# Tanh in blocks of four rows in the last round, and expert tiles placed by another count in the last three rounds

**Trace summary.** How to read it: one execution, slowest core, us unless ns; L and a number is a source line. 1 busy time by engine, 2 the same in 40 slices (tenths; PEclk the granted TensorE clock), 3 DMA queues, 4 the chain that set the end, 5 groups by cost and what they waited for, 6 DMA issues and landing times.

```text
span 1463.6 us, 25616 instructions
## 1 busy us (share of the span) xinstructions
PE 1221.3 (83%) x8562; PEld 768.9 (53%) x8562; DVE 988.1 (68%) x2395; ACT 1033.4 (71%) x1750; POOL 204.2 (14%) x202
## 2 busy tenths in 40 slices
PE   5577777799888888988879888876679899899997
PEld 2356555454544445545445443331235567789996
DVE  3579998879999979999997998856541104511111
ACT  0223432499999979999979999999899996223331
POOL 1010111101011010110101102100330101322222
PEclk9578988799999989999998999887779999999998
DMA  6970000000000000000000000007223334466662
GB/s 211 347 219 1 0 0 0 0 1 4 1 4 3 0 12 1 2 2 0 2 6 7 3 1 3 3 1 298 101 74 122 97 105 124 146 186 177 177 181 66
DMA packets 49508, 98.41 MB, mean 67 GB/s; under 512 B 6920, under 2 KB 39304, under 8 KB 42760
## 3 DMA queue, kind: packets, MB, share of 16 engines
q1 hardware_dynamic: 40680, 88.17, 17.8%
q0 software_dynamic: 7152, 8.53, 3.4%
q10 hardware_dynamic: 1584, 0.53, 0.2%
HBM read 67.74 MB, written 30.28 MB: 67 GB/s over the span
## 4 chain that ended last, share of the span: by engine, by line
PE 34%; DVE 30%; ACT 22%; issue 9%; POOL 2%; DMA 1%; ACTq 1%; DVEq 0%; SPq 0%; POOLq 0%
ACT arena L681 18%; PE pa L1954 8%; PE pf L1974 7%; PE pr L1756 5%; PE pf L1701 2%; DVE arena L1120 2%; DVE arena L1133 2%; DVE arena L1078 2%; PE pf L1742 2%; DVE arena L942 2%; PE pf L1719 2%; DVE arena L1109 2%; PE pa L1645 1%; DVE arena L1082 1%; DVE arena L1135 1%
## 5 line engine op out<-in xcount | busy, mean ns | idle before, releaser
L681 ACT ACTIVATE arena<-arena 128x512 f32<-128x512 f32 x1248 | 775.8, 716 | 47.3 <-PE pr L1756 24.4
L1756 PE MATMUL pr<-arena 128*32 128x512 f32 x2496 | 354.0, 655 | 68.9 <-ACT arena L681 64.5
L1756 PEld LDWEIGHTS pr<-arena 128*32 128x32 f32 x2496 | 64.1, 113 | 245.0 <-ACT arena L681 170.2
L765 ACT ACTIVATE arena<-pa,arena 128x128 f32<-128x128 f32 x312 | 87.8, 377 | 137.2 <-PE pa L1954 136.7
L1954 PE MATMUL pa<-arena 128*128 128x128 f32 x1248 | 151.3, 280 | 12.6 <-ACT arena L765 8.8
L1954 PEld LDWEIGHTS pa<-arena 128*128 128x128 f32 x1248 | 148.8, 197 | 22.7 <-issue 16.7
L1974 PE MATMUL pf<-arena 128*128 x624 | 144.0, 383 | 0.7 <-issue 0.7
L1974 PEld LDWEIGHTS pf<-arena 128*128 128x128 f32 x624 | 116.4, 191 | 23.3 <-issue 7.7
L1495 DVE TENSOR_SCALAR arena<-arena 128x1 int32<-128x1 f32 x39 | 6.0, 154 | 149.4 <-PE pf L1941 149.4
L1509 DVE TENSOR_TENSOR arena<-pf,arena 128x256 f32<-128x256 f32 x39 | 16.6, 425 | 125.4 <-PE pf L1974 118.6
L587 POOL DMA_INDIRECT out<-arena x39 | 60.8, 1558 | 278.3 <-DVE arena L1511 263.2
(11 more groups left out here) (276 smaller groups left out, 1827.1 us busy)
## 6 DMA issues: line engine op xcount, KB each, us to landing
arena<-in_w SPq DMA_DIRECT2D x47, 1024.0 KB, 13.2
rows_d<-arena SPq DMA_DIRECT2D x1, 17028.0 KB, 60.9
arena<-rows_d SPq DMA_DIRECT2D x39, 132.0 KB
arena<-in_x SPq DMA_DIRECT2D x2, 1024.0 KB, 12.4
rho_d<-arena SPq DMA_DIRECT2D x64, 20.0 KB
arena<-rho_d SPq DMA_DIRECT2D x4, 320.0 KB, 3.4
arena<-in_mask SPq DMA_DIRECT2D x2, 616.0 KB, 9.8
arena<-in_w_up_t SPq DMA_DIRECT2D x1, 1024.0 KB, 9.8
```

The costliest lines, as they stand in the source:

```text
L681: nc.scalar.activation(ring[:, k % RING, :], feat_t[:, u, c, :], ACT.Tanh, bias=col).then_inc(h_ready, 1)
L765: v = nc.scalar.activation(hid_t[m % 2][:, n], hid_acc[:, n], ACT.Gelu_apprx_tanh, bias=bias_up[:, bass.ds(e * FC + f, 1)])
L1756: v = mm(pr[32 * j:32 * j + 32, :], window[:, c, 31 - r:63 - r], ring[:, kk % RING, :], start=r == 0 and c == 0, stop=last)
```

**Old kernel.**

| what | value |
|---|---|
| time, median of 3 runs | 1467.82 us |
| time of the profiled execution | 1465.36 us |
| its span in the trace | 1463.6 us |
| ScalarE busy | 1033.4 us (71%) |
| TensorE matmul busy | 1221.3 us (83%) |
| VectorE busy | 988.1 us (68%) |
| tanh rows, whole kernel | 1248 activations, 775.8 us |
| gelu, whole kernel | 312 activations, 87.8 us |
| ScalarE's tanh line in the chain that ended last | 18% of the span |

**Reference program.**

```python
def _L1_xattn_ref(features, masks, textual_features, q_masks, Ws, W, w, b, Wcw, bcw, Wcb, bcb):
    txt_proj = jnp.einsum('btd,de->bte', textual_features, Ws)
    feat_proj = jnp.einsum('bfd,de->bfe', features, W)
    h = jnp.tanh(txt_proj[:, None, :, :] + feat_proj[:, :, None, :] + b[None, None, :, :][..., 0, :])
    rho = jnp.einsum('bftd,d->bft', h, w[:, 0])
    ...
def _L1_ffn_ref(x, router_w, w1, b1, w2, b2):
    ...
    for e in range(E):
        h = new_gelu(x_flat @ w1[e].T + b1[e])
        out_e = h @ w2[e].T + b2[e]
        output = output + cw[:, e:e + 1] * out_e
```

**Change tried.** In round 3 of the last unit the sum feat_t + txt_bias is written into the ring by VectorE, row by row, and ScalarE applies tanh in place to a block of four rows (three in two of the 20 blocks) in one activation without a bias. The ring serves there as three blocks of four slots. The expert tiles of rounds 1, 2 and 3 are now two, four and three instead of one, four and four, with the first tile's row transposes, first product and gelu earlier in round 1. In rounds 2 and 3 the gelu stands, in ScalarE's order, at the row after which TensorE comes to the next `up`. VectorE's order of its tile work, group 1's routing and the copies of rounds follows.

```diff
-        EARLY = 9
-        ROUND_AT = [0, 4, 8]
+        ROUND_AT = [0, 5, 8]
+        WIDE = [(k, c, r, len([j for rr, cc, j in ORDER if (rr, cc) == (r, c)])) for k, r, c in
+                ((i, r, c) for i, (r, c, j) in enumerate(ORDER) if j == 0)]
+        def wide_slot(q):
+            return 4 * (q % 3)
...
+            def wide_rows(q0, q1):
+                for q in range(q0, q1):
+                    act.wait_ge(sums_ready, q + 1)
+                    h = ring[:, wide_slot(q):wide_slot(q) + WIDE[q][3], :]
+                    nc.scalar.activation(h, h, ACT.Tanh).then_inc(h_ready, WIDE[q][3])
...
-            tanh_rows(L, 1, 24, 52)
+            tanh_rows(L, 1, 24, 54)
             picks_exp_of(1)
-            tanh_rows(L, 1, 52, 68)
+            tanh_rows(L, 1, 54, 60)
             gelu(0)
-            tanh_rows(L, 1, 68, ROUND)
-            for it in range(2, IT):
-                tanh_rows(L, it, 0, 14)
-                for k in range(4):
-                    gelu(4 * it - 7 + k)
-                    tanh_rows(L, it, 18 * k + 14, min(18 * k + 32, ROUND))
+            tanh_rows(L, 1, 60, 76)
+            gelu(1)
+            tanh_rows(L, 1, 76, ROUND)
+            tanh_rows(L, 2, 0, 8)
+            for k in range(4):
+                gelu(k + 2)
+                tanh_rows(L, 2, 20 * k + 8, min(20 * k + 28, ROUND))
+            wide_rows(0, 2)
+            gelu(6)
+            wide_rows(2, 8)
+            gelu(7)
+            wide_rows(8, 14)
+            gelu(8)
+            wide_rows(14, len(WIDE))
...
+            def wide_sums(q0, q1):
+                n0 = (UNITS * IT - 1) * ROUND
+                for q in range(q0, q1):
+                    k, c, r, n = WIDE[q]
+                    if q < 3:
+                        dve.wait_ge(h_used, n0 + 4 * q + 4)
+                    else:
+                        dve.wait_ge(h_used, n0 + RING + WIDE[q - 3][0] + WIDE[q - 3][3])
+                    for j in range(n):
+                        tt = (IT - 1) * TI + (L * NTU // NTB * M + 4 * r + j)
+                        v = nc.vector.tensor_scalar(ring[:, wide_slot(q) + j, :], feat_t[:, L, c, :], txt_bias[:, c, tt:tt + 1], None, ALU.add)
+                    v.then_inc(sums_ready, 1)
...
-            route_picks(1)
-            route_gates(1)
-            route_places(1)
             dve.wait_ge(bias_y_in, 16)
             dve.wait_ge(tiles_ready, 1)
             take_rows(0)
+            route_picks(1)
+            route_gates(1)
             take_rows(1)
+            route_places(1)
+            take_rows(2)
+            take_y(0)
+            rho_round(L, 1)
+            take_rows(3)
+            take_y(1)
             lay_tiles(1)
...
+            take_rows(7)
+            wide_sums(0, 2)
+            rho_round(L, 2)
+            wide_sums(2, 3)
+            take_y(5)
+            wide_sums(3, 5)
+            take_rows(8)
+            wide_sums(5, 8)
+            take_y(6)
+            wide_sums(8, 11)
+            take_rows(9)
+            wide_sums(11, 14)
+            take_y(7)
+            wide_sums(14, 17)
+            take_rows(10)
+            wide_sums(17, len(WIDE))
+            rho_round(L, 3)
+            take_y(8)
...
-            tanh_rows(L, 1, 36, 44)
+            tanh_rows(L, 1, 36, 40)
+            turn_rows(0)
+            tanh_rows(L, 1, 40, 44)
             router(1)
-            tanh_rows(L, 1, 44, 52)
-            ranks(1)
-            tanh_rows(L, 1, 52, 60)
+            tanh_rows(L, 1, 44, 48)
             pe.wait_ge(experts_in, 16 * E)
-            turn_rows(0)
             up(0)
             turn_rows(1)
-            tanh_rows(L, 1, 60, ROUND)
+            tanh_rows(L, 1, 48, 56)
+            ranks(1)
+            tanh_rows(L, 1, 56, 64)
             up_next(0)
+            tanh_rows(L, 1, 64, 72)
             down(0)
...
+            tanh_rows(L, 1, 72, ROUND)
+            up_next(1)
+            down(1)
+            for k in range(4):
+                m = k + 2
+                a = 20 * k
+                tanh_rows(L, 2, a, a + 8)
+                up_next(m)
+                tanh_rows(L, 2, a + 8, min(a + 16, ROUND))
+                if k == 3:
+                    tanh_rows(L, 2, a + 16, ROUND)
+                down(m)
+                if k < 3:
+                    tanh_rows(L, 2, a + 16, a + 20)
+            for k in range(3):
+                m = k + 6
+                a = 24 * k
+                tanh_rows(L, 3, a, a + 8)
+                up_next(m)
+                tanh_rows(L, 3, a + 8, a + 20 if k < 2 else ROUND)
+                down(m)
+                if k < 2:
+                    tanh_rows(L, 3, a + 20, a + 24)
```

More of the change, by code:

```diff
@@ L329, in build @@
         h_ready = sem("h_ready")
+        sums_ready = sem("sums_ready")
         h_used = sem("h_used")
@@ L1534, in _ @@
             take_rows(0)
+            route_picks(1)
+            route_gates(1)
             take_rows(1)
+            route_places(1)
[4 more added lines that the diff above has]
+            take_y(1)
             lay_tiles(1)
[L1537 to L1540, removed]
+            for m in range(2, 5):
                 take_rows(m + 2)
[L1542 to L1545, removed]
                 take_y(m)
+            take_rows(7)
[16 more added lines that the diff above has]
+            take_y(8)
             take_rows(11)
@@ L1745, in tanh_rows @@
             def tanh_rows(u, it, k0, k1):
+                wide = isinstance(u, int) and isinstance(it, int) and u * IT + it == UNITS * IT - 1
                 n0 = (it + u * IT) * ROUND
@@ L1755, in tanh_rows @@
                         last = c == DC - 1 and 4 * (r + 1) + j >= TI
-                        v = mm(pr[32 * j:32 * j + 32, :], window[:, c, 31 - r:63 - r], ring[:, kk % RING, :],
+                        slot = kk % RING
+                        if wide:
+                            q = WIDE.index(next(w for w in WIDE if w[0] <= kk < w[0] + w[3]))
+                            slot = wide_slot(q) + kk - WIDE[q][0]
+                        v = mm(pr[32 * j:32 * j + 32, :], window[:, c, 31 - r:63 - r], ring[:, slot, :],
                                start=r == 0 and c == 0, stop=last)
```

**Predicted.** ScalarE was taken to set the pace through round 3, which would take about 44.5 us, 12 us shorter; with waits lost around the moved gelu the sum was 13 to 14 us less: 1454 us expected, between 1448 and 1463.

**Outcome.** The kernel now needs 0.75% less time.

The kernel after takes 1455.43 us (median of 1455.30, 1455.43 and 1459.08) against 1467.82 us: a ratio of 0.9925, 95% interval 0.9909 to 0.9942.

The account below looks back on a forecast made before the run.

Parts of the forecast that it names:

- ScalarE sets the pace, so its round counts: Rounds 1 to 3: ScalarE is busy 39.49 of 40 us; its round 3 goes from 56.6 to about 44.5 us.
- Four rows in one activation at 1.82 instead of 2.48 us: Round 3 on ScalarE: one 2,048-column activation takes about 1.82 us when calls overlap, against 2.48 us for four rows.
- A sum takes about 0.41 us in a series: Round 3 on VectorE: a 512-column sum takes an estimated 0.49 us, some 0.41 in a series, 1.7 us for four.
- the way to the other side: Round 3: sums at 1 ns per column make VectorE the bound at 57 us, kernel near 1471 us; slower 0.06.
- Waits of the loop, 2.5 us: Round 3's three-slot loop: 2.5 us for the start and stretches with TensorE in expert tiles or VectorE in tile rows.
- less than 35 us of work: Round 3 on TensorE: its own work was claimed to stay below 35 us.
- The moved gelu costs nothing in round 1: Round 1 on ScalarE: the ninth gelu costs 2 us, but the first gelu should lose its 2.05 us wait.
- A few smaller waits may go: Named beside the gelu moved into round 1: a few smaller waits may vanish; no size given.
- What follows only starts earlier: Behind round 3: the later work only starts earlier; no separate size given.

**Why the prediction was right, and where its terms were off.**

The main cause of the 12.4 us is that ScalarE, which set the pace, finished the last tanh round in 45.4 us instead of 58.1; the two rounds ahead of it changed by 0.4 us. Taken one step after the other, the new places of expert tiles and gelus alone brought the round to 53.8 us (4.4 less), VectorE's sums with tanh still row by row to 47.7 (6.0 less, since ScalarE no longer reads a bias operand), and four rows in one activation to 45.4 (2.3 less).

**ScalarE sets the pace, so its round counts: right.** The prediction gave the round 56.6 us before (its terms add up to 56.8) and 44.5 after, 12 us less; the trace has 58.1 and 45.4, 12.7 less. Both forecasts were low, by 1.5 and 0.9 us, and that they nearly cancel is luck. Before, ScalarE idled for 2.0 us of the round waiting for ring slots, most of it ahead of the window of 40 us that the prediction read; after, the waits for sums were 1.1 us more than it allowed. TensorE, at the full granted clock in the window, followed: from the exponential of group 1's attention, which lies early in the last round but two, to that of group 2's, behind the last round, the kernel became 11.5 us shorter.

**Four rows in one activation at 1.82 instead of 2.48 us: the size was right, and there are two causes.** The prediction took the two times from two rows, one with a bias read per partition and one without, and laid the difference to the block. The change does both at once, so the time could not show the mistake. (A biased row follows the one before after 0.612 us; the prediction's 0.62 divides by 18 a time that holds the last row's end.) In the kernel after a block follows a block after 1.81 us (0.452 us per row, from 0.612). With VectorE's sums but tanh still row by row a row took 0.520 us, and round 3 took 47.7 us against 53.8 with biased rows at the same places: 6.0 us of the gain are the missing bias operand. Putting a wait in front of each of those rows left them at 0.520 us, and giving biased rows one wait for four left them at 0.612 us: the waits cost nothing. Tanh in place, the third difference, takes as long for 2,048 columns without a bias as tanh from another buffer (3.71 and 3.72 us for two). The block itself saves another 0.068 us per row, 5.3 us for 78, of which only 2.3 arrive (45.4 against 47.7 us), mainly because the waits for sums grow from 0.9 to 3.6 us once ScalarE is faster.

The Trainium skill, ScalarE: Activation LUTs, "What ACT_TABLE_LOAD costs", gives an activation 186 ns + 0.833 ns per column, 93 ns more for each operand read per partition, and an overlap of 93 ns between neighbours. The traces agree for tanh rows of 512 columns: by it they would follow each other after an estimated 0.520 us without and 0.613 us with a bias, measured 0.520 and 0.612.

**A sum takes about 0.41 us in a series: right**, 0.40 measured, with a mean of 0.483 us for one against the estimated 0.49. So the way to the other side, sums at twice that price with VectorE as the bound, did not come.

**Waits of the loop, 2.5 us: too small.** They were 3.6 us, in four pieces. The three blocks of the ring do not cover an expert product on TensorE and the sums behind it: the longest wait, 1.53 us, began when TensorE had just come back from such a product of 4.0 us, and the next sums were still to be written. With VectorE's sums left out round 3 took 42.6 us, so VectorE's step costs 2.8 us of it. In that run ScalarE waited 0.71 us for TensorE, so TensorE, to which the prediction gave less than 35 us of work, did not set the pace; how long its work alone takes no run shows.

**The moved gelu costs nothing in round 1: right.** The prediction set 2 us for it against a wait of 2.05 us that the first gelu would lose. The wait is gone, and from the exponential of group 1's attention to the last round it took 106.9 us with six gelus, 106.5 with five. "A few smaller waits may go" did not come true there: the waits of 1.88 and 0.51 us behind it gave way to four of 0.43 to 0.83 us. But round 3 gained what the prediction did not list: its ring waits of 1.53 and 0.51 us went. Before, TensorE stood idle for 3.10 us for a gelu that came late in ScalarE's order, then took 5.40 us at a mean granted clock of 0.69 for a product that takes 3.84 us at 1.00 without such a wait, and the ring filled up meanwhile; with the gelu at TensorE's row this is gone. So the placement alone shortened that round by 4.4 us, and the kernel by 2 us (0.3 to 3.7). With the tiles as before, but the gelus of the last round at TensorE's rows and the blocks in, TensorE did not wait there either, so this hangs on the gelu's row and not on the moved tile.

**What follows only starts earlier: nearly.** From the exponential of group 1's attention to the end of the round ScalarE took 12.3 us less, but the span of the profiled execution shrank by 10.1 us only (its time by 9.9). That exponential itself came 0.45 us later. Behind the round 0.8 us went where the gelu of tile 10 waited 5.50 us for TensorE's product instead of 4.68: ScalarE had become faster than what it waits for next. And 1.0 us went in the last group of experts, where TensorE waited 2.98 us for its first rows to land instead of 0.74 and then 0.95 us for VectorE instead of 2.17. That end took 230.1 us before, 231.1 after and up to 233.7 in the traces of six other kernels with the same work in it, 2.5 us apart in two that differ in the last round's waits alone, so the 1.0 us can be spread; one trace of each kernel does not show whether the change has a part in it, and why the end spreads was not tested. That the medians differ by 12.4 us, as much as ScalarE's own stretch, is therefore partly chance.

**What to carry to other kernels.**

An activation with a bias read per partition is dearer than one without (0.092 us at 512 columns), so where ScalarE sets the pace and an idle engine can add the bias, the sum is worth moving even before any calls are merged. When a saving is read from two rows of a profile, look at all in which their instructions differ, operands too, not only at the size. When a third engine joins a ring, compare its lead with the longest absence of its reader plus the writer's step: here 5.56 us stood against 6.8, and part of the gain came back as waits (a longer ring was not run). Where one engine's order holds a step that another engine waits for, put it where the other comes to it: here TensorE's wait of 3.10 us went with it, and ScalarE's of 2.0 for ring slots.

**What the runs showed of the hardware.**

The bias operand costs an activation of 512 columns 0.092 us of 0.612 (by exclusion of the waits and of tanh in place), and a wait that is already met in front of each costs nothing that can be seen (12.48 and 12.47 us for 24 rows). The matrix product of 32 instructions took TensorE 3.84 us at a granted clock of 1.00 straight behind other work, and 5.40 us at a mean of 0.69 behind 3.10 us of idle time. The position of one and the same instruction, the exponential of group 1, spread over 4.6 us from trace to trace, and the common end over 3.6 us, about a third of the change's whole effect each: single times could not have ranked these kernels, lengths between common marks could.
